# Small bias rows through ScalarE's queue with 14 dummy products, layer norm scales without 1/den, one load call a line, and a new order of all calls

**Profile.** The page is one execution under the profiler, slowest core; times in us unless marked ns, Lnnn a source line. Parts: engine busy times, 40 slices in busy tenths (PEclk is TensorE's granted clock), DMA queues, the critical chain, the costliest instruction groups (busy, mean ns, idle before and its releaser), DMA issues.

```text
span 410.0 us, 9489 instructions; the slowest of 8 cores (404.3 to 410.0 us)
## 1 busy us (share of the span) xinstructions
PE 386.5 (94%) x3170; PEld 356.0 (87%) x3170; DVE 308.0 (75%) x1165; ACT 232.5 (57%) x721; POOL 211.6 (52%) x335
## 2 busy tenths in 40 slices
PE   6799999999999999999999999999999999999770
PEld 6789999988998999899988889998999999989650
DVE  2363867668878877996999988867765845788996
ACT  3368897848614724413638967947863544445342
POOL 2202040627417755566578673662663551756885
PEclk9899999999999999999999999889999999999995
DMA  7995050100310000310002422010010000000012
GB/s 171 241 141 155 10 145 29 58 2 13 115 49 2 1 2 2 116 58 2 2 2 59 96 80 60 2 58 2 3 58 2 2 14 1 14 2 21 21 38 78
DMA packets 15216, 19.75 MB, mean 48 GB/s; under 512 B 1344, under 2 KB 15168, under 8 KB 15168
## 3 DMA queue, kind: packets, MB, share of 16 engines
q1 hardware_dynamic: 15168, 19.14, 17.8%
HBM read 17.57 MB, written 1.57 MB: 47 GB/s over the span
## 4 chain that ended last, share of the span: by engine, by line
PE 81%; DVE 6%; DMA 3%; ACT 2%; issue 2%; POOL 2%; SPq 1%; DVEq 0%; ACTq 0%; POOLq 0%
PE psum L103 20%; PE psum L105 18%; PE psum L104 18%; PE psum L661 5%; PE psum L570 5%; PE psum L584 3%; PE psum L559 3%; DMA v_bias<-in_L_gnn_bv_dram 3%; PE psum L631 3%; PE psum L623 2%; PE psum L718 2%; PE psum L511 1%; ACT probs L1178 1%; DMA edge<-in_adjT_dram 1%; PE psum L593 1%
## 5 line engine op out<-in xcount | busy, mean ns | idle before, releaser
L1178 ACT ACTIVATE probs<-scores,neg_max 128x128 f32<-128x128 f32 x192 | 74.3, 393 | 10.9 <-DVE neg_max L1715 10.9
L103 PE MATMUL psum<-high,hT_low 128*128 128x384 f32 x192 | 69.2, 360 | 0.3 <-ACT linear L1285 0.3
L105 PE MATMUL psum<-high,hT_high 128*128 128x384 f32 x192 | 64.7, 337 | 0.0
L104 PE MATMUL psum<-low,hT_high 128*128 128x384 f32 x192 | 64.7, 337 | 0.0
L1715 DVE CUSTOM_DVE_ANT_0 scores<-psum,edge_bias 128x128 f32<-128x128 f32 x192 | 43.0, 285 | 6.5 <-PE psum L559 3.9
L103 PE MATMUL psum<-xT_high,low 128*128 128x256 f32 x144 | 43.0, 298 | 2.0 <-DVE low L1659 1.1
L2787 POOL TENSOR_TENSOR z<-z,gain 128x384 f32<-128x384 f32 x28 | 30.1, 1075 | 27.6 <-DVE z L1891 21.3
L103 PE MATMUL psum<-hT_high,low 128*128 128x256 f32 x144 | 42.5, 295 | 0.6 <-DVE hT_low L1897 0.6
L105 PE MATMUL psum<-xT_high,high 128*128 128x256 f32 x144 | 41.4, 287 | 0.0
L104 PE MATMUL psum<-xT_low,high 128*128 128x256 f32 x144 | 41.3, 287 | 0.0
L105 PE MATMUL psum<-hT_high,high 128*128 128x256 f32 x144 | 40.5, 281 | 0.0
(11 more groups left out here) (160 smaller groups left out, 1125.5 us busy)
## 6 DMA issues: line engine op xcount, KB each, us to landing
out_dram<-x SPq DMA_DIRECT2D x8, 192.0 KB, 1.9
x<-in_x_dram SPq DMA_DIRECT2D x1, 1152.0 KB, 14.1
raw<-in_L_gnn_WlT_dram SPq DMA_DIRECT2D x2, 576.0 KB, 6.6
raw<-in_L_gnn_WsT_dram SPq DMA_DIRECT2D x2, 576.0 KB, 6.2
raw<-in_L_gnn_WrT_dram SPq DMA_DIRECT2D x2, 576.0 KB, 5.0
raw<-in_L_gnn_W_leftT_dram SPq DMA_DIRECT2D x2, 576.0 KB, 3.9
raw<-in_L_gnn_W_rightT_dram SPq DMA_DIRECT2D x2, 576.0 KB, 4.0
raw<-in_L_gnn_W_linT_dram SPq DMA_DIRECT2D x2, 576.0 KB, 5.4
```

The costliest lines, as they stand in the source:

```text
L103: pe.matmul(out, sl, mh, start=(i == 0), stop=False)
L104: pe.matmul(out, sh, ml, start=False, stop=False)
L105: last = pe.matmul(out, sh, mh, start=False, stop=(i == n - 1))
L1178: ins = act.activation(core.probs[:, g, pos, :], core.scores[:, g, pos, :], ACT.Exp, scale=-1.0, bias=core.neg_max[:, g, pos:pos + 1], acc ...
```

**Old kernel.**

| what | value |
|---|---|
| time, median of 3 runs | 411.24 us (410.86 to 411.99) |
| the profiled execution, time / span of its slowest core (core 4) | 411.72 us / 410.0 us |
| spans of the 8 cores | 406.3, 408.4, 404.3, 407.7, 410.0, 407.5, 408.7, 409.6 us |
| mean granted TensorE clock, cores 0 to 3 / 4 to 7 (median) | 0.987 / 0.976 |
| core 4 busy: TensorE, VectorE, ScalarE, GpSimd | 386.5, 308.0, 232.5, 211.6 us |
| chain that ended last, by engine | TensorE 81%, VectorE 6%, DMA 3% |
| TensorE of core 4 busy from 30 to 340 us | 308.3 of 310 us |
| TensorE of core 4 busy from 370 to 400 us / from 400 us | 25.4 of 30 us / none |
| load of x for graphs 2 to 7 (1152 KB), issue to landing | 14.1 us |

**Reference program.**

```python
# L0: attention of 12 heads, masked by adj, with biases on q, k and v
scores = q k^T / sqrt(32) + beta*adj;  scores = where(adj > 0, scores, -9e15)
out = softmax(scores) v
# L1, two steps; a = softmax(h h^T / sqrt(384))
delta = a * adj;  attn = delta / (delta.sum(-1) + 1e-10)
ctx = (attn*upper)(h Wl^T + bl) + diag(attn)*(h Ws^T + bs) + (attn*lower)(h Wr^T + br)
h = relu((ctx - mean) / sqrt(var + 1e-12) * ln_w + ln_b)
# L2: attention of 12 heads, output projection
# L3, two steps
delta = exp(u) * adj;  attention = delta / (delta.sum(2) + 1e-10)
ctx = attention @ (h W_lin^T + b_lin)
h = relu((ctx - mean) / (std(ddof=1) + 0.001) * ln_a + ln_b)
# after each layer
x = layernorm(x + layer(x))            # eps 1e-5
```

**Modification.** Four things at once. The biases of q and k and beta are loaded by ScalarE's queue, ahead of all else that ScalarE does, and have a semaphore of their own; the bias of v stays in SyncE's queue and is no longer waited for with them. The second lot of dummy products has 14 instead of 3, and stands ahead of the transposes of pair 0 instead of behind them. The scales of the layer norms in L1 and L3 are formed from the unnormalised variance and den instead of from the reciprocal of den and its square, and the norms after a layer form their shift with one GpSimd operation instead of two. The lists of calls of TensorE, ScalarE, VectorE, GpSimd have another order nearly all through; that of the loads is the same but for the three rows, and for the second L3 wait that now stands behind the first rows.

```diff
-    load_row(0, core.q_bias[:, :], a["L0_gnn_bq"])
-    load_row(0, core.k_bias[:, :], a["L0_gnn_bk"])
-    load_row(0, core.beta[:, :], row(a["L0_gnn_beta"], 1))
...
+    def load_small_rows():
+        act.dma_start(core.q_bias[:, :], a["L0_gnn_bq"]).then_inc(core.small_rows_loaded, 16)
+        act.dma_start(core.k_bias[:, :], a["L0_gnn_bk"]).then_inc(core.small_rows_loaded, 16)
+        act.dma_start(core.beta[:, :], row(a["L0_gnn_beta"], 1)).then_inc(core.small_rows_loaded, 16)
...
-WARM_UPS = 6, 3
+WARM_UPS = 6, 14
...
+    warm_up(1)
     transpose_x(0, 0)
     transpose_x(0, 1)
-    warm_up(1)
     project_q(0, 0)
...
     def scale_biases():
-        dve.wait_ge(core.rows_loaded[0], 16 * 4)
+        dve.wait_ge(core.small_rows_loaded, 16 * 3)
...
     # L1, denominator
-        chain.done(dve.reciprocal(core.inv[:, s, one], core.den[:, s, one]), ("inv", k, s, g))
-    def inverse_squared(k, s, g):
-        dve.tensor_tensor(core.inv_squared[:, s, one], core.inv[:, s, one], core.inv[:, s, one], ALU.mult)...
+        dve.tensor_scalar(core.den_eps[:, s, one], core.den[:, s, one], core.den[:, s, one], DIGCN_EPS, ALU.mult,
+                          ALU.mult).then_inc(core.den_ready[s], 1)
     # L1, variance and scale
-        dve.tensor_scalar(core.ln_var..., core.ln_mv[:, s, g, 1:2], core.inv_squared[:, s, g:g + 1], DIGCN_EPS, ALU.mult, ALU.add)
+        dve.bn_aggr(out=core.ln_mv[:, s, g, :], in_=core.ln_stats[:, s, g, :]).then_inc(core.var_ready[s], 1)
-        pool.tensor_tensor(core.ln_scale..., core.ln_pow..., core.inv..., ALU.mult)
+        pool.tensor_tensor(core.ln_var..., core.ln_mv[:, s, g, 1:2], core.den_eps..., ALU.add)
+        pool.tensor_tensor(core.ln_scale..., core.ln_var..., core.half_neg[:, 0:1], ALU.pow)
     # L3, scale
-        dve.tensor_scalar(core.ln_var..., core.ln_mv[:, s, g, 1:2], core.inv_squared[:, s, g:g + 1], None, ALU.mult)
-        dve.tensor_scalar(core.sigma_eps..., core.ln_pow..., UNBIASED, SIGMA_EPS, ALU.mult, ALU.add)
+        dve.tensor_scalar(core.sigma_eps..., core.ln_pow..., UNBIASED, core.den_eps..., ALU.mult, ALU.add)
-        dve.reciprocal(core.sigma_inv..., core.sigma_eps...)
-        dve.tensor_tensor(core.ln_scale..., core.sigma_inv..., core.inv..., ALU.mult)
+        dve.reciprocal(core.ln_scale..., core.sigma_eps...)
     # norm after a layer, GpSimd
-        pool.tensor_tensor(core.y_scaled_mean..., core.y_meanvar[:, g, 0:1], core.y_rstd..., ALU.mult)
-        pool.tensor_tensor(core.y_shift..., core.y_scaled_mean..., core.minus_one[:, 0:1], ...
+        pool.tensor_scalar(core.y_shift..., core.y_meanvar[:, g, 0:1], core.y_rstd..., -1.0, ALU.mult, ...
...
     # the new order, a piece of TensorE's list as it is in all lists
     project_k(1, 0)
-    project_k(1, 1)
     transpose_probs(0, 0, 0)
     transpose_probs(0, 0, 1)
-    transpose_probs(0, 0, 2)
     project_q(1, 0)
     project_q(1, 1)
+    transpose_probs(0, 0, 2)
+    project_k(1, 1)
+    transpose_probs(0, 1, 0)
+    heads_product(0, 0)
     project_q(1, 2)
```

More of the change, by code:

```diff
@@ L441, in load_adjT, with load_first, load_x, load_adj @@
         sp.dma_start(core.edge[:, p % 2, :, 1, :], adjT_in[p, :, :, :]).then_inc(core.adjT_loaded[p % 2], 16)
[L444 to L447, removed]
+    def load_first(c):
         sp.dma_start(core.raw[:, 0, c, :], mats[0][c * P:(c + 1) * P, :]).then_inc(core.first_loaded[c], 16)
-    load_matrix(1)
-    load_row(0, core.q_bias[:, :], a["L0_gnn_bq"])
-    load_row(0, core.k_bias[:, :], a["L0_gnn_bk"])
-    load_row(0, core.beta[:, :], row(a["L0_gnn_beta"], 1))
[L453 to L458, removed]
+    def load_x(n, first, last):
+        sp.dma_start(core.x[:, first:last, :], x_in[:, first:last, :]).then_inc(core.x_loaded[n], 16)
+    def load_adj(n, first, last):
+        sp.dma_start(core.adj[:, first:last, :], adj_in[:, first:last, :]).then_inc(core.adj_loaded[n], 16)
+    def load_v_bias(n):
+        load_row(2 * n, core.v_bias[:, n, :], row(a["L2_gnn_bv" if n else "L0_gnn_bv"]))
+    def load_o_bias():
+        load_row(2, core.o_bias[:, :], row(a["L2_gnn_bo"]))
+    def load_rows1(s):
         for r, b in enumerate(("L1_gnn_bl", "L1_gnn_bs", "L1_gnn_br")):
@@ L462, in load_and_store, with load_rows3 @@
         load_row(1, core.shift[:, s, :], row(a["L1_gnn_ln_b"][s, :]))
[L463 to L472, removed]
+    def load_rows3(s):
         sp.wait_ge(core.l1_lin_ready[s], 6 * PAIRS)
         sp.wait_ge(core.z_ready[s], 2 * PAIRS)
-    for s in range(2):
         load_row(3, core.bias[:, s, 0, :], row(a["L3_gnn_b_lin"][s, :]))
@@ L478, in load_and_store, with store_graph @@
         load_row(3, core.shift[:, s, :], row(a["L3_gnn_ln_b"][s, :]))
-    for m in range(15, MATRICES):
-        load_matrix(m)
+    def store_graph(n):
+        sp.wait_ge(core.out_ready, n + 1)
+        sp.dma_start(out_view[:, n:n + 1, :], core.x[:, n:n + 1, :]).then_inc(core.out_stored, 16)
+    load_x(0, 0, 1)
+    load_first(0)
+    load_x(1, 1, 2)
+    load_first(1)
+    load_first(2)
+    load_matrix(1)
+    load_adj(0, 0, 2)
+    load_matrix(2)
+    load_v_bias(0)
+    load_x(2, 2, 8)
+    load_adj(1, 2, 8)
+    load_rows1(0)
+    load_rows1(1)
+    load_matrix(3)
+    load_matrix(4)
+    load_matrix(5)
+    load_v_bias(1)
+    load_o_bias()
+    load_adjT(0)
+    load_adjT(1)
+    load_matrix(6)
+    load_matrix(7)
+    load_matrix(8)
+    load_matrix(9)
+    load_matrix(10)
+    load_matrix(11)
+    load_matrix(12)
+    load_matrix(13)
+    load_matrix(14)
+    load_rows3(0)
+    load_rows3(1)
+    load_matrix(15)
+    load_matrix(16)
+    load_matrix(17)
+    load_matrix(18)
     load_adjT(2)
     load_adjT(3)
-    for n in range(2 * PAIRS):
-        sp.wait_ge(core.out_ready, n + 1)
-        sp.dma_start(out_view[:, n:n + 1, :], core.x[:, n:n + 1, :]).then_inc(core.out_stored, 16)
+    store_graph(0)
+    store_graph(1)
+    store_graph(2)
+    store_graph(3)
+    store_graph(4)
+    store_graph(5)
+    store_graph(6)
+    store_graph(7)
     sp.wait_ge(core.out_stored, 16 * 2 * PAIRS)
-WARM_UPS = 6, 3
+WARM_UPS = 6, 14
 IDENTITY_READY, CONSTS = 3, 8
@@ L1033, in tensor_program @@
     linear3(5, 0, 1)
+    transpose_probs(7, 0, 1)
+    transpose_probs(7, 0, 2)
     scores3(5, 0, 0)
@@ L1356, in scalar_program @@
     exponentials(2, 0, 1)
+    q_out(3, 0)
+    probs_out(1, 1, 2)
+    probs_out(2, 0, 0)
+    q_out(3, 1)
+    heads_copy(1, 1)
     exponentials(2, 0, 2)
-    probs_out(1, 1, 2)
-    q_out(3, 0)
-    q_out(3, 1)
+    exponentials(2, 1, 0)
     exponential(0, 0, 1)
-    heads_copy(1, 1)
-    exponentials(2, 1, 0)
+    normalise(2)
+    probs_out(2, 0, 1)
+    h_out(1, 0, 0)
+    probs_out(2, 0, 2)
+    normalise(3)
     exponentials(2, 1, 1)
     exponentials(2, 1, 2)
-    normalise(2)
-    h_out(1, 0, 0)
-    probs_out(2, 0, 0)
-    probs_out(2, 0, 1)
-    probs_out(2, 0, 2)
+    h_out(1, 0, 1)
+    probs_out(2, 1, 0)
     heads_copy(2, 0)
-    probs_out(2, 1, 0)
-    normalise(3)
-    h_out(1, 0, 1)
+    split_high(6)
     probs_out(2, 1, 1)
+    split_high(7)
     q_out(3, 2)
-    split_high(6)
-    split_high(7)
     exponential(1, 0, 0)
@@ L1834, in denominator @@
         chain.wait(("den", k, s, g))
-        chain.done(dve.reciprocal(core.inv[:, s, one], core.den[:, s, one]), ("inv", k, s, g))
-    def inverse_squared(k, s, g):
-        one = slice(g, g + 1)
-        chain.wait(("inv", k, s, g))
-        dve.tensor_tensor(core.inv_squared[:, s, one], core.inv[:, s, one], core.inv[:, s, one], ALU.mult).then_inc(
-            core.inv_ready[s], 1)
+        dve.tensor_scalar(core.den_eps[:, s, one], core.den[:, s, one], core.den[:, s, one], DIGCN_EPS, ALU.mult,
+                          ALU.mult).then_inc(core.den_ready[s], 1)
     def masked_delta(k, s, g):
@@ L1867, in join @@
         dve.wait_ge(core.ctx_done[s], n + 1)
-        dve.wait_ge(core.inv_ready[s], n + 1)
+        dve.wait_ge(core.den_ready[s], n + 1)
         dve.wait_ge(core.l1_lin_ready[s], 3 * n + 3)
@@ L1883, in z_variance @@
         chain.wait(("ln_stats", k, s, g))
-        chain.done(dve.bn_aggr(out=core.ln_mv[:, s, g, :], in_=core.ln_stats[:, s, g, :]), ("ln_mv", k, s, g))
-        chain.wait(("ln_mv", k, s, g))
-        dve.tensor_scalar(core.ln_var[:, s, g:g + 1], core.ln_mv[:, s, g, 1:2], core.inv_squared[:, s, g:g + 1],
-                          DIGCN_EPS, ALU.mult, ALU.add).then_inc(core.var_ready[s], 1)
+        dve.bn_aggr(out=core.ln_mv[:, s, g, :], in_=core.ln_stats[:, s, g, :]).then_inc(core.var_ready[s], 1)
     def centre(k, s, g):
@@ L1942, in denominator3 @@
             dve.wait_ge(core.scale_ready[s], 2 * k)
-        chain.done(dve.tensor_scalar(core.den[:, s, one], core.delta_sum[:, s, one], SUM_EPS, None, ALU.add), ("den", k, s, g))
-        chain.wait(("den", k, s, g))
-        chain.done(dve.reciprocal(core.inv[:, s, one], core.den[:, s, one]), ("inv", k, s, g))
-    def inverse_squared3(k, s, g):
-        one = slice(g, g + 1)
-        chain.wait(("inv", k, s, g))
```

(188 more changed lines are left out.)

1151 lines of the change are left out of this document (523 added, 628 removed).

**Forecast.** TensorE was taken to bound the kernel from 30 us to the tail, so only head and tail could give: 411.2 - 2.7 (head) - 0.8 (tail) = 407.7 us. The range was 404.6 to 411.0 us.

**After the run.** The kernel now needs 0.9% less time.

| what | before | after |
|---|---|---|
| time, median (range), 6 runs each | 411.06 us (409.75 to 412.11) | 407.10 us (406.47 to 409.13) |
| profiled execution, time / span of its slowest core | 411.72 / 410.0 us | 409.13 / 407.4 us (core 1) |
| spans of the 8 cores | 404.3 to 410.0 us | 403.3 to 407.4 us |
| first projection starts, mean of 8 cores | 8.5 us | 10.9 us |
| first scores of a head, mean of 8 cores (range) | 20.3 us (18.0 to 22.2) | 20.3 us (18.9 to 22.2) |

The ratio is 0.991, with a 95% interval of 0.9881 to 0.9939: about 3.9 us faster. The rows from "first projection" down come from the two traces, one execution each. The traced execution of the kernel before isn't typical in one thing: from 200 to 300 us its cores 4 and 5 had a granted clock of 0.98 and its cores 6 and 7 one of 0.96, and cores 0 to 3 of 1.00.

The account below looks back on a forecast made before the run.

Parts of the forecast that it names:

- the head: Start of the kernel: 2.73 us wait and 1.6 us of low clock go, dummies give some back; about -2.7 us.
- the tail: End of the kernel: each layer norm loses short serial operations; with their gaps about -0.8 us over the last ones.
- In the middle TensorE is full: Middle: shorter scales and new order count for nothing, as TensorE has no time to give there.
- The 4.6 us: Idle time between 370 and 400 us, which the new order may shift either way; no gain counted.
- The 14 dummies: Head: dummy products ahead of the transposes take 3.4 to 6.8 us; 1.5 us counted as given back.
- the low clock of 7 to 12 us (0.66) stays: Head: nothing fills the wait behind the transposes any more, so the clock of 0.66 remains.
- The way to the other side: Dummies delay the first projection 4 us, the order opens a 1.5 us wait near the tail: 412.5 us; chance of slower 0.10.

**Why the total was right, and which steps of it were not.**

The cause. The kernel went from 411.06 to 407.10 us (ratio 0.991), and two things did it. With the small rows alone moved it took 409.5 us, a gain of 1.4 us by the ratio and 1.0 us by the medians: the mean core gained nothing, and the slowest came nearer to it. The other 2.4 us (409.5 to 407.1), the larger part, need the shorter layer norm scales and the new order of calls together. With every list put back into the old order the kernel took 412.5 us, and 409.7 us when the rows of L3 were loaded as before as well. So, given everything else, the new order is worth 2.6 us (409.7 - 407.1), or 5.4 us where the new list of loads is in. With the new order and the long scales it took 418.7 us. Neither part was seen to pay without the other: short scales in the old order added nothing to what the small rows had given (409.7 against 409.5 us).

In the traces, against the kernel with the small rows alone, the part behind the last product is 0.9 us shorter (11.7 to 10.8 us) and the stretch from the transposes of pair 1 to that product 1.0 us (372.2 to 371.2 us). The second gain is made at the end of the stretch. In the last 30 us up to the end of the last product TensorE was idle for 3.0 us before, 2.3 us with the short scales in the old order, and 1.3 us after; with the new order and the long scales it was 4.4 us. The largest of these waits, 1.2 us for the low part that VectorE makes in L3, was still 1.1 us with the short scales in the old order, and went with the new one.

Point by point. That the total came within 0.6 us of the 407.7 us is in part luck, as two errors cancel: the head was taken about 1.3 us too high, and what the order and the scales give beyond the tail was put at nothing and is about 1.6 us.

- "In the middle TensorE is full, so the shorter scales and the new order count for nothing there; the order may shift the 4.6 us of idle between 370 and 400 us either way": the term put at nothing is the step that failed. For the full part it held: TensorE was busy 308.3 of 310 us from 30 to 340 us, and ahead of the last 30 us of its work its idle time was 2.7 us before and after. The 4.6 us were misread in part, since 1.6 us of them lie behind the last product, which ended at 398.4 us. Of the 3.0 us that were left 1.7 us were gained. The whole stretch got 1.0 us shorter and not 1.7, as TensorE's busy time in it is longer (367.2 instead of 366.3 us, mean of cores 0 to 3); why isn't known. More important, a full TensorE is full only as long as the order feeds it: other pairings of the same orders and scales cost up to 11.9 us of idle time there. The forecast should have priced the order as a risk of several us in both directions, and not as zero.
- The head, forecast as -2.7 us (4.3 gained, 1.5 given back by the dummies): mis-sized in both terms. The mechanism was seen on the slowest core as forecast: the wait of 2.7 us for the third matrix and the low clock of 0.53 behind it went. But with the small rows alone moved the kernel gained 1.4 us. The rows, 3.5 KB in all, were issued beside the first loads of x, the second load of x (192 KB) took 6.1 instead of 4.0 us on core 4, and the first projection began at 10.3 instead of 8.5 us. The mean core gained nothing in its span (406.5 against 406.6 us), and the slowest came nearer to it. The forecast took one core, the slowest of one execution, and counted its whole wait as gained.
- The 14 dummies, counted as 1.5 us: nothing. With 3 of them behind the transposes the changed kernel took 407.2 us, against 407.1 with 14. The step "the low clock of 7 to 12 us (0.66) stays" failed: on core 4 the granted clock there was 0.66 before, 0.63 with 3 dummies and 1.00 with 14. The first projection started 1.3 us later with 14 dummies than with 3 (11.3 against 9.9 us), and the clock made up for it: first scores at 20.2 against 20.4 us.
- The tail, forecast as -0.8 us: right in size. Behind the last product 10.8 us instead of 11.6. It came with the short scales in the old order too (11.0 us).
- The way to the other side, 412.5 us by a late first projection and a wait near the tail: the first projection did slip, by 2.4 us on average, and cost no more than the gain behind it. What would have made 412.5 us is the list of loads. Written as one call a line it isn't neutral: rows of L3 (576 KB) are now issued right behind the matrix W_right, which then lands in up to 7.9 instead of 3.8 to 4.4 us. In the old order ScalarE waits 4.2 us for it and TensorE 3.2 us. The kernel before with the short scales and this list of loads, but without the new order, took 414.1 us: there the matrix landed in up to 7.5 us, and TensorE waited up to 2.9 us. In the new order that split stands some 20 us later: on a core where the matrix took 7.4 us and had landed by 220.4 us, it begins at 243.0 us and waits for nothing. The forecast passed over this term, which the order hid.

The rows bear out the Trainium skill in two places. "DMA: Bandwidth & Descriptors", section "Issuing engines are not separate DMA queues", says that DMAs from ScalarE and SyncE run on the same 16 DMA engines and interleave, and that another engine saves only the time to initiate them. The trace agrees that the queues aren't apart: the second load of x took 6.1 instead of 4.0 us with three small rows issued beside it from the other queue. "SBUF — State Buffer", section "Who interferes with whom", says that a VectorE instruction with two SBUF inputs contends with a GpSimd instruction that reads SBUF, and that the order of issue decides which of the two blocks. The trace agrees with that too: the same pair of instructions took 1.35 us (VectorE, first) and 2.16 us (GpSimd) in one kernel, and 1.00 us (GpSimd, first) and 2.10 us (VectorE) in the other.

What stays open. The order and the scales could not be separated cleanly, since the long scales have calls for which the new order has no place. How much of the 8 us lost with the long scales is a bad placement of those calls wasn't tried. Cores 4 to 7 of the kernel before had a granted clock of 0.96 to 0.98 between 200 and 300 us in the profiled execution, and a middle of 373.5 to 374.9 us against 371.9 to 372.2 us on cores 0 to 3. The order doesn't bring it with it, as the kernel with the small rows alone has the same order and had 1.00 and 372.2 us; what caused it isn't known. The short scales in the old order made the middle 1.1 us longer; 0.6 us of that is one longer wait for VectorE, and the cause of the rest is open. The account of the middle rests on one profiled execution of each kernel, the times on 4 to 20. The 2.6 us of the order are a difference of medians; by the ratios to the kernel before, each taken beside its own runs of it, they are 3.1 us.

**What to carry to other kernels.**

Where several engines run long hand-ordered lists against each other, an order and the lengths of the calls in it are one thing: shortening calls in the old order gave nothing here, the new order with the old calls lost 8 us, and both together gained. So a full engine in the profile doesn't bound what a reordering can lose, only what it can win, and the win is to be looked for where the engine isn't full, here in its last 30 us. When a wait is taken from the slowest core, look at the cores that don't have it, and at what the moved load is now issued beside: what the slowest core gains is capped by where the others are. And a list of loads tidied up has to be read for each wait that changed its place.

**What the runs showed of the hardware.**

- Three rows of 1.5, 1.5 and 0.5 KB, issued from ScalarE's queue beside the first loads and not behind them, made the second load of x (192 KB, SyncE's queue) land in 5.7 to 6.1 instead of 3.5 to 5.1 us, while the first one stayed at 2.4 to 3.2 us. The row of 0.5 KB itself took 6.5 us on core 4, where it had taken 5.9 us from SyncE's queue.
- A matrix of 576 KB with 576 KB of rows issued right behind it landed in 3.8 to 7.9 us, depending on the kernel and the core, and in 3.8 to 4.6 us with the rows issued later: here a later load slowed an earlier one in the same queue.
- In the changed kernel with the old order a wait of TensorE of 3.2 us at 226 us was followed by a granted clock of 0.51 from 230.5 to 233.9 us, in the middle of the kernel too.
- Which of VectorE and GpSimd started first changed with the shorter scales, which have one small GpSimd instruction less in front. In the old order VectorE was first on all cores with the long scales (its split of weights took 1.35 us and GpSimd's addition 2.16 to 2.18 us), and GpSimd was first on all cores with the short ones (1.00 us, and 2.1 us for the split). The sum of the two was 3.5 and 3.1 us.
